# A one-layer Perceiver block on 8 cores: residual kept with features on the rows, and a softmax shift laid by VectorE under four score steps

## The edit

The residual of the tail is kept with the features on the rows (two blocks of 128 rows by 64 tokens), so that the output projections take the weight as the stationary operand and write what the next projection reads; no transpose stands between them, and one copy or addition by VectorE does. Sums of squares over the features, which ScalarE's accumulation gave before, are now products of the squares with a column of ones, one for each half of the rows. The mean of the residual is gathered in a PSUM column by narrow products. The fillers in the tail are fewer, and the masks of both small layers are laid earlier. One expert's part goes to ScalarE as before, but the third instead of the fourth.

In the cross attention the value bias is added to the attention's output on VectorE, the product for it (project_bias) goes, and the residual enters the output's bank by a product with the identity (project_x). The shift of the second seven steps is computed once (the item H, ahead of step 7), copied to SBUF, and for steps 10 to 13 laid into their banks by a VectorE copy of 128 by 1024 elements (128x512 for step 13) in place of the two matmuls. Two additions of sums move ahead of step 7, and the item B moves behind the last additions. The centring of one small weight moves into the first small layer on VectorE.

```diff
...
-          ("A", 4), ("SHIFT", 1), ("P", 6), ("S", 7), ("S", 8), ("P", 7), ("A", 5), ("A", 6), ("S", 9), ("S", 10), ("P", 8),
-          ("P", 9), ("S", 11), ("S", 12), ("A", 7), ("P", 10), ("P", 11), ("A", 8), ("A", 9), ("B",), ("S", 13), ("A", 10),
-          ("A", 11), ("A", 12), ("A", 13), ("P", 12), ("P", 13)]
+          ("A", 4), ("SHIFT", 1), ("H", 7), ("P", 6), ("A", 5), ("A", 6), ("S", 7), ("S", 8), ("P", 7), ("S", 9), ("S", 10), ("P", 8),
+          ("P", 9), ("S", 11), ("S", 12), ("A", 7), ("P", 10), ("P", 11), ("A", 8), ("A", 9), ("S", 13), ("A", 10),
+          ("A", 11), ("A", 12), ("A", 13), ("B",), ("P", 12), ("P", 13)]
...
+LAID = [10, 11, 12, 13]
...
+        x_ps, mean_ps = bank[0][:, 0:P], bank[0][0:NQ, P:P + 1]
+        qk_ps, sl_ps = bank[1], banks[:, 4:8]
+        v_ps = [bank[4][:, 4 * NQ + i * GL * DH:4 * NQ + (i + 1) * GL * DH] for i in range(2)]
+        ss_ps = [bank[5][:, 4 * NQ + i:4 * NQ + i + 1] for i in range(2)]
+        a_ps, ss2_ps = bank[6][:, 4 * NQ:5 * NQ], bank[3][:, 0:1]
...
-            pool.wait_ge(src_ready, 1)
-            pool.tensor_scalar(a[:], x1[:], a_scale[:], None, ALU.mult).then_inc(a_ready, 1)
-            pool.wait_ge(means_ready, 2)
-            pool.wait_ge(src_ready, 2)
-            pool.tensor_scalar(x1a[:], a1[:], mean_sum[:, 1:2], None, ALU.subtract).then_inc(pool_step, 1)
-            pool.wait_ge(pool_step, 2)
-            pool.tensor_tensor(x1a[:], x1a[:], x1[:], ALU.add).then_inc(x1a_ready, 1)
-            pool.wait_ge(means_ready, 3)
-            pool.wait_ge(src_ready, 3)
-            pool.tensor_scalar(x2[:], x2c[:], mean_sum[:, 2:3], None, ALU.add).then_inc(x2_ready, 1)
+            pool.wait_ge(ht_ready, 1)
+            pool.tensor_tensor(a_t[:], x1_t[:], a_scale[:].unsqueeze(1).to_broadcast([P, DC, NQ]), ALU.mult).then_inc(a_ready, 1)
...
-            def score(s):
+            def shift(s):
...
+                slot_taken(("S", s))
+                n, r = len(tiles(k)), rows(tiles(k)[0])
+                for w in range(2):
+                    half = slice(w * NQ, (w + 1) * NQ)
+                    out = s_banks(s)[w][0:r, 0:2 * P * n].rearrange("p (j m) -> p j m", j=n)
+                    m = spread[half, c].rearrange("p j m -> p (j m)")
+                    ins = pe.matmul(out, ones[half, 0:r], m.unsqueeze(1).to_broadcast([NQ, n, 2 * P]), start=True, stop=True,
+                                    skip_group_check=True)
+                if s == NK:
+                    ins.then_inc(shift_full, 1)
...
+            def score(s):
+
+                c, k = STEPS[s]
+                if s in LAID:
+                    pe.wait_ge(laid, LAID.index(s) + 1)
+                elif s == NK:
+                    pe.wait_ge(shift_kept, 1)
+                else:
+                    shift(s)
...
-            def project_bias():
-                pe.wait_ge(bias_ready, 1)
-                pe.wait_ge(o_ready, 1)
-                for i, part in enumerate((bv_wo_hi, bv_wo_lo)):
-                    pe.matmul(out_ps[:, 0:DM + 1], ones[:], part[:], start=False, stop=True, skip_group_check=True)
+            halves = [slice(f * NQ, (f + 1) * NQ) for f in range(2)]
+
+            def project_x():
+
+                pe.wait_ge(xbo_centred, 1)
+                pe.wait_ge(p_ready, 2 * LAST_OF[0] + 2)
+                for f in range(DC):
+                    pe.matmul(x_ps[:, f * NQ:(f + 1) * NQ], x_bo[0:NQ, f * P:(f + 1) * P], ident[0:NQ, 0:NQ], start=(f == 0),
+                              stop=True, skip_group_check=True)
 
             def project_out(c):
                 pe.wait_ge(o_ready, c + 1)
-                for f in range(2):
-                    ins = pe.matmul(out_ps[f * NQ:(f + 1) * NQ, 0:DM], o_n[:, c, :], wo[:, c, :],
+                pe.wait_ge(wo_centred, 1)
+                for f in range(DC):
+                    ins = pe.matmul(x_ps[:, f * NQ:(f + 1) * NQ], wo[:, c, f * P:(f + 1) * P], o_n[:, c, :],
                                     start=False, stop=True, skip_group_check=True)
                 if c == DC - 1:
                     ins.then_inc(out_full, 1)
+
+            def mask_scores(i):
+
+                pe.matmul(sl_ps[:, i, 0:4 * NQ], ident_b[:], mask_b[:].unsqueeze(1).to_broadcast([P, 4, NQ]),
+                          start=True, stop=True, skip_group_check=True)
+
+            def add_mean(mean_at, src):
+
+                for e in range(2):
+                    ins = pe.matmul(mean_ps, src(e), wo_mean[:, mean_at, e:e + 1], start=False, stop=True, skip_group_check=True)
+                return ins
...
+            def sum_squares(out, start):
+                for c in range(DC):
+                    for tok in halves:
+                        ins = pe.matmul(out[tok], squared[:, c], ones[:, 0:1].bitcast(F32), start=(start and c == 0), stop=True,
+                                        skip_group_check=True)
+                return ins
...
+            pe.wait_ge(p_ready, 2 * LAST_OF[2] + 2)
+            mask_scores(0)
+            mask_scores(1)
             keep_clock(2)
             project_out(1)
-
-            def turn_rows(n, src):
-
-                keep_clock(2)
-                pe.wait_ge(src_ready, n)
-                for c in range(DC):
-                    ins = pe.transpose(turn_ps[:, c * NQ:(c + 1) * NQ], src[0:NQ, c * P:(c + 1) * P], ident[0:NQ, 0:NQ])
-                ins.then_inc(h_full, 1)
+            mask_scores(2)
+            mask_scores(3)
 
             for L in range(2):
                 n = L + 1
-                turn_rows(n, (x1, a1)[L])
-
+                src = (x1_t, a1_t)[L]
+                sl = sl_ps[:, :, L * 2 * NQ:(L + 1) * 2 * NQ]
                 pe.wait_ge(wlat_ready, 2 if L == 0 else 4)
-                keep_clock(1)
                 pe.wait_ge(ht_ready, n)
-                for at, out, full in ((slice(0, QKH), qk_ps, qk_full), (slice(QKH, QKV), v_ps, v_lat_full)):
-                    for e in range(DC):
-                        for f, tok in enumerate(halves):
-                            ins = pe.matmul(out[tok, 0:at.stop - at.start], h_t[:, e, :], w_lat[L][:, e, f, at],
-                                            start=(e == 0), stop=(e == DC - 1))
-                    ins.then_inc(full, 1)
-
-                if L:
-                    pe.wait_ge(el_ready, 2)
-                for i in range(2 * GL):
-                    pe.matmul(sl_ps[:, i, :], ident_b[:], mask_b[:].unsqueeze(1).to_broadcast([P, 2, NQ]),
-                              start=True, stop=True)
-                keep_clock(6)
+                for e in range(DC):
+                    for f, tok in enumerate(halves):
+                        ins = pe.matmul(qk_ps[tok, 0:QKH], src[:, e, :], w_lat[L][:, e, f, 0:QKH],
+                                        start=(e == 0), stop=(e == DC - 1))
+                ins.then_inc(qk_full, 1)
+                pe.wait_ge(squared_ready, n)
+                sum_squares(ss_ps[L], False).then_inc(ss_full, 1)
+                for e in range(DC):
+                    for f, tok in enumerate(halves):
+                        ins = pe.matmul(v_ps[L][tok], src[:, e, :], w_lat[L][:, e, f, QKH:QKV],
+                                        start=False, stop=True, skip_group_check=True)
+                ins.then_inc(v_lat_full, 1)
+
+                if L == 0:
+
+                    for c in range(DC):
+                        ins = pe.matmul(a_ps, ones[:].bitcast(F32), squared[:, c], start=False, stop=True, skip_group_check=True)
+                    ins.then_inc(a_full, 1)
+                    keep_clock(2)
...
+                else:
+
+                    pe.wait_ge(wo_centred, 2)
+                    for e in range(2):
+                        for f in range(DC):
+                            pe.matmul(x_ps[:, f * NQ:(f + 1) * NQ], wo_lat_c[:, e, f * P:(f + 1) * P], ol_t[:, e * NQ:(e + 1) * NQ],
+                                      start=False, stop=True, skip_group_check=True)
...
-                keep_clock(3, bank[1])
+
+                if L == 0:
+                    add_mean(0, lambda e: o_n[:, e, :])
+                else:
+                    add_mean(1, lambda e: ol_t[:, e * NQ:(e + 1) * NQ])
+                keep_clock(1, bank[1])
                 pe.wait_ge(oln_ready, n)
                 pe.transpose(ot_ps[:, 0:P], ol_n[:].rearrange("p h d -> p (h d)"), ident).then_inc(ol_turned, 1)
                 keep_clock(1, bank[1])
                 pe.wait_ge(olt_ready, n)
-                pe.wait_ge(wo_centred, 2 + L)
+                if L:
+                    pe.wait_ge(wo_centred, 3)
                 for e in range(2):
-                    for tok in halves:
-                        ins = pe.matmul(att_ps[tok, 0:DM], ol_t[:, e * NQ:(e + 1) * NQ], wo_lat[L][:, e, :],
-                                        start=(e == 0), stop=(e == 1))
-                ins.then_inc(att_full, 1)
-
-            turn_rows(3, x2c)
-            keep_clock(3)
+                    for f in range(DC):
```

(194 more changed lines are left out.)

63 lines of the change are left out of this document (24 added, 39 removed).

## The computation

```python
# x (8, 64, 256), ctx (8, 1601, 256); all float32
x = x + cross_attention(layernorm(x), ctx, ctx)   # 16 heads of 16, biases, softmax over 1601
def attn_block(h):                                # h = layernorm(x)
    h = h + global_latent_attn(rmsnorm(h) * w1)   # 16 heads, 4 kv heads, rope, qk-norm, causal over 64
    h = h + local_gqa_attn(rmsnorm(h) * w2)       # the same form with other weights
    return h
x = x + attn_block(layernorm(x))
def ffn(h):                                       # h = layernorm(x)
    p = softmax(h @ router_w.T + router_b)        # 8 experts
    e = argmax(p)
    return (h @ expert_w[e].T + expert_b[e]) * max(p)
x = x + ffn(layernorm(x))
```

## Where the time went without the edit

| | |
|---|---|
| device time, three runs | 93.76, 101.14, 101.67 us |
| the profiled execution's own time | 93.97 us |
| its span, slowest of 8 cores | 92.2 us (90.7 to 92.2) |
| TensorE (PE) busy in the span | 82.5 us, 89% |
| VectorE (DVE) busy | 51.0 us, 55% |
| ScalarE (ACT) busy | 39.8 us, 43% |
| GpSimd (POOL) busy | 32.5 us, 35% |
| score steps of the second half of the heads | from about 47 to 61 us of the span |
| serial tail | from about 60.4 us to the end |

### Its profile

One profiled execution on the slowest core, in us unless ns is written; L12 is line 12 of the kernel. 1 busy time (PEld: TensorE's weight loads), 2 busy tenths in 40 slices (PEclk: granted clock), 3 DMA queues, 4 the chain that ended last, 5 costly groups with the idle time before them and its releaser, 6 DMA issues.

```text
span 92.2 us, 2474 instructions; the slowest of 8 cores (90.7 to 92.2 us)
## 1 busy us (share of the span) xinstructions
PE 82.5 (89%) x1032; PEld 57.5 (62%) x1032; DVE 51.0 (55%) x107; ACT 39.8 (43%) x94; POOL 32.5 (35%) x54
## 2 busy tenths in 40 slices
PE   5999578979999999999998999979989998999970
PEld 1375347748888887997867989644444363545420
DVE  0347175777667505697779999263612352235810
ACT  5147197942332266628208556205641363123020
POOL 7000000399995009686607995000400330012000
PEclk9999999999999999999999999999999999999997
DMA  2979899999730000000000000000000000000001
GB/s 22 315 175 241 274 322 299 235 241 328 249 142 0 0 0 7 0 0 7 0 7 7 4 7 0 7 0 0 7 0 0 0 0 0 7 0 0 0 0 28
DMA packets 3099, 6.76 MB, mean 73 GB/s; under 512 B 328, under 2 KB 1936, under 8 KB 2960
## 3 DMA queue, kind: packets, MB, share of 16 engines
q1 hardware_dynamic: 3088, 6.60, 26.0%
HBM read 6.53 MB, written 0.07 MB: 72 GB/s over the span
## 4 chain that ended last, share of the span: by engine, by line
PE 62%; DVE 15%; DMA 9%; ACT 6%; issue 3%; SPq 2%; DVEq 0%
PE banks L477 11%; DMA raw<-ctx_dram 9%; PE banks L563 8%; PE banks L577 5%; PE banks L413 4%; PE banks L750 4%; PE banks L599 4%; DVE maxima L965 4%; PE banks L559 4%; PE banks L733 2%; PE banks L722 2%; PE banks L529 2%; PE banks L516 2%; PE banks L686 2%; PE banks L463 2%
## 5 line engine op out<-in xcount | busy, mean ns | idle before, releaser
L393 POOL TENSOR_TENSOR p_sum<-probs 128x256 f32<-128x256 f32 x22 | 15.9, 753 | 12.9 <-ACT probs L845 11.1
L965 DVE TENSOR_REDUCE maxima<-banks 128x2 f32<-128x896 f32 (+4 forms) x11 | 15.1, 1369 | 7.8 <-PE banks L529 5.2
L845 ACT ACTIVATE probs<-banks 128x512 f32<-128x512 f32 (+1 forms) x28 | 13.7, 571 | 12.7 <-PE banks L563 12.7
L413 PE MATMUL banks<-ident_b 128*128 128x512 bf16 x39 | 11.3, 382 | 0.0
L563 PE MATMUL banks<-qb_hi,k_lo 64*128 64x256 f32 (+1 forms) x52 | 8.0, 277 | 0.0
L563 PE MATMUL banks<-qb_lo,k_hi 64*128 64x256 f32 (+1 forms) x52 | 8.0, 277 | 0.0
L563 PE MATMUL banks<-qb_hi,k_hi 64*128 64x256 f32 (+1 forms) x52 | 8.0, 276 | 0.0
L577 PE MATMUL banks<-probs,v 128*32 128x128 f32 (+1 forms) x208 | 7.5, 276 | 0.4 <-ACT probs L845 0.2
L477 PE MATMUL banks<-wv_hi,ctx_hi 128*128 128x256 f32 (+1 forms) x26 | 7.8, 300 | 0.0
L808 ACT ACTIVATE v<-banks 128x512 f32<-128x512 f32 (+1 forms) x7 | 4.0, 568 | 8.0 <-PE banks L477 7.9
L477 PE MATMUL banks<-wv_lo,ctx_hi 128*128 128x256 f32 (+1 forms) x26 | 7.3, 282 | 0.0
(11 more groups left out here) (178 smaller groups left out, 162.7 us busy)
## 6 DMA issues: line engine op xcount, KB each, us to landing
ew<-expert_w_dram SPq DMA_DIRECT2D x1, 2048.0 KB, 15.1
raw<-ctx_dram SPq DMA_DIRECT2D x1, 450.0 KB, 9.0
raw<-ctx_dram SPq DMA_DIRECT2D x2, 224.0 KB, 4.8
raw<-ctx_dram SPq DMA_DIRECT2D x1, 448.0 KB, 8.1
lqkv<-l_wqkv_dram SPq DMA_DIRECT2D x1, 384.0 KB, 9.1
with_wk<-with_wk_dram SPq DMA_DIRECT2D x1, 263.5 KB, 2.9
raw<-ctx_dram SPq DMA_DIRECT2D x1, 256.0 KB, 3.2
wq<-wq_dram SPq DMA_DIRECT2D x1, 256.0 KB, 8.3
```

What stands on the lines that cost most here:

```text
L393: pool.tensor_tensor(p_sum[n // 2 % PS][w][:], at[:, 0], at[:, 1], ALU.add).then_inc(psum_ready, 1)
L413: pe.matmul(idle, what[:], what[:].unsqueeze(1).to_broadcast([P, 4, P]), start=True, stop=True)
L845: act.activation(probs[s % PR][w][0:r, 0:n].rearrange("p t m -> p (t m)"), s_banks(s)[w][0:r, 0:n * 2 * P], ACT.Exp, scale=DH ** -0.5).the ...
L965: dve.tensor_reduce(out, src[:, :, 0:at.stop - at.start], AX.X, ALU.max).then_inc(m_taken, 1)
```

## Measured

The edit cost 8.2% of the run time.

The changed kernel takes 100.87 us (median, 100.46 to 101.94); the ratio to the kernel before is 1.082, interval 1.063 to 1.101. It is slower by 8%, where 89.5 us was forecast. (Two of the first four executions of the kernel before took about 101 us; the ratio compares its lower level, near 93.5 us, and sixteen later executions took 93.2 to 96.8 us, median 93.68.)

The account below looks back on a forecast made before the run. TensorE's pace was taken to bound the cross attention's second half, a serial chain the tail. Gains of 1.1 us (stage) and 3.3 us (tail), 4.4 us together, off 93.97 us gave 89.5 us, range 87.5 to 97.

Parts of the forecast that it names:

- strongest way to the other side: Tail and score steps: fewer fillers drop the clock to 1.2 GHz, late VectorE copies add 2 us; 96.5 us, slower 0.04.
- The rival for the clock: Score stage, posed with the follow-up runs: TensorE's pause while VectorE lays shifts lets the clock go; no chance given.
- the score stage gains 1.1 us: Cross attention: 1.6 us of shift matmuls go, 0.5 us comes back elsewhere, 1.0 us of new waiting; net gain 1.1 us.
- the seams of the tail shorten: Tail, between projections: one copy replaces addition, transposes and copy; gains 0.9 us at first and second seam, 0.8 at third.
- the projection takes 0.5 us with 64 columns: Tail output projections: 1.11 us with 257 columns becomes 0.5 with 64, twice, and 0.3 us less for the first.
- The later head scale: Tail, two layers: new work on the chain, about 0.8 us together with the sums of squares ahead of the experts.

## Looking back

### Why the prediction was wrong

**The main cause is the clock, and the prediction had it only as its strongest way to the other side.** The change took most of the filler matmuls (matmuls whose result nobody reads, there to keep TensorE busy) out of the serial tail and made the real products narrow (64, 32 or 1 column), and the clock granted to TensorE fell from 2.4 to 1.2 GHz for eight of the 40 slices of the span, from about 72 us to 92 us. With 14 of the 23 dropped fillers put back and nothing else the changed kernel took 94.70 instead of 100.87 us and kept the clock at 1.0 on all cores. With fillers taken out of the kernel before, and nothing else, that slowed by 4.3% and its clock fell on most cores. Both ways the fillers decide. It is no chance of the execution either: all eight executions without the fillers, of the changed kernel and of the same with every shift laid by TensorE, took 100.25 us or more, and all seventeen with the fillers back took 94.92 us or less. Whether the narrow products add to the fall was not tried. The prediction reckoned the tail from durations at the full clock, gave 4% to a slower kernel and priced the fall at 5 us of matmuls, which ended at 96.5 us. What it cost was more, 6.2 us by the time of the kernel. On the slowest core the chain from the first small layer's output projection to the end took 24.8 us (71.73 to 96.57), before 18.2 us (71.15 to 89.31): 20.5 of the 24.8 us ran at half rate, and there almost all of the chain is TensorE's. And the clock is not the whole miss: with the clock held the changed kernel still took 94.70 us, 5.2 us above the forecast of 89.5, by the steps below. The range, 87.5 to 97 us, was also said to hold the like of the kernel before's second level near 101 us, which it does not reach. The Trainium skill ("TensorE: Matmul & The Clock Gate", "What's actually happening") says that "the default state is throttled, and activity releases the throttle" and that the gate has only two states, half and full rate. On the two states this trace agrees, with 1.00 and 0.50 and nothing between except in stretches that hold the change itself. On activity the fillers' return agrees, but on core 1 of the changed kernel the clock fell after TensorE had been busy for 6.9 of the 8 us from 62 to 70 us.

**The rival for the clock fell.** TensorE's pause in the score stage (3.87 us busy of 5, 16 us ahead of the fall) was another possible reason. With the shifts laid by TensorE the pause went (4.79 of 5) and the clock still fell, at 100.29 us; with the fillers back the pause stayed and the clock held.

**The step "the score stage gains 1.1 us" failed in sign.** From the shift's spreading to the last output product the stage took 16.84 us, before 15.42: 1.4 us lost. 0.8 us of it is the laying by VectorE: eight matmuls worth 1.7 us went, and the copies of 1.23 us each (the estimate had said over 1.2) had to be done in VectorE's fixed order, between the sums of the first half and each other. On the chain of the slowest core this reads so:

```profile
50.54 1.23 DVE banks L1145
51.77 0.47 DVE o_rec L1054
...
53.71 0.71 DVE banks L1145
54.42 0.42 issue
54.84 1.22 DVE banks L1145
56.06 0.04 issue
56.10 0.97 PE banks L582 x12
```

For 5.5 us VectorE's row of work, not TensorE's, sets the pace. The size of a copy was estimated well; 1.0 us of waiting had been allowed for all of them, and what was missed is that three of them and the finishing of the sums stand one behind the other. By the time of the kernel, the laying costs 1.2 us with the fillers back (94.70 with it, 93.53 without) and 0.6 us without them (100.87 and 100.29). The other 0.6 us of the stage stays when the laying is gone. That stretch holds the new order of the items: the step's shift is asked for first and TensorE waits 0.5 us for it, where before it did a value product in that wait; and the residual's product with the identity and the first output projection (0.59 + 0.59 us) stand now behind the last sums, where the bias product and its projection took 0.43 + 0.58 us. The prediction had expected 0.5 us back from that pair; it costs 0.2 us more. No run undid the order alone, so how the 0.6 us divides between these two is read and not shown.

**The step "the seams of the tail shorten" held, its size partly.** At the full clock the seam behind the first small layer took 0.54 us instead of 1.28, a gain of 0.74 where 0.9 was forecast; the identity product with the scaled residual (0.45 us) now fills it. With the fillers back, two of them (0.43 us) stand in that seam too, and it takes 0.88 us. There the three seams take 0.65, 0.88 and 0.64 us, before 1.25, 1.28 and 1.61: 2.0 us gained where 2.6 were forecast.

**The step "the projection takes 0.5 us with 64 columns" failed.** It took 1.10 us for eight passes, as before with 257 columns (1.11); the first output projection took 0.66 us, before 0.65. Turning the product round made the weight matrix the stationary operand, 128 columns wide instead of 64, and its load takes longer:

```profile
L789 PE MATMUL banks<-ol_t,wo_lat 128*128 128x64 f32 x8 | 1.1, 281 | 0.2 <-ACT ol_t L958 0.2
...
L789 PEld LDWEIGHTS banks<-ol_t,wo_lat 128*128 128x128 f32 x8 | 1.0, 191 | 0.5 <-ACT ol_t L958 0.5
```

against, in the kernel before:

```profile
L733 PE MATMUL banks<-wo_lat,ol_t 128*64 128x257 f32 x16 | 2.2, 393 | 0.3 <-ACT ol_t L890 0.3
...
L733 PEld LDWEIGHTS banks<-wo_lat,ol_t 128*64 128x64 f32 x16 | 1.0, 136 | 1.4 <-ACT ol_t L890 1.1
```

A pass of few columns takes 1.10 / 8 = 138 ns, and TensorE's weight loads fill 1.0 us of that 1.1. In the same tail eight passes of 32 columns over a stationary operand of 64 columns take 0.26 us, 33 ns each. So it reads as if what was saved in columns is spent in loads. But the products with 64 stationary columns also go to two halves of the rows in turn, and no run changed the width alone, so this cause is read and not shown. The Trainium skill ("TensorE: Matmul & The Clock Gate", "LDWEIGHTS (loading the stationary operand)") has the time of a load grow with its columns, P / 1.2 ns for P columns, by which 64 more would take 53 ns, an estimate; the trace agrees in the step, 191 - 136 = 55 ns, while each load as a whole is some 84 ns above that formula. The three projections had been counted for 1.5 us of gain and gave none.

**Where the tail's gain went.** With the fillers back and the laying undone the tail took 26.72 us, before 27.29: 0.6 us gained, where 3.3 were forecast. The seams gave 2.0 us, and the projections' 1.5 us never came. On the other side stand the narrow products for the mean behind each small attention (0.2 us longer there, twice), the sums of squares ahead of the experts (0.23 us), the experts themselves, between which the products for the mean stand (0.4 us), and the last sum over the experts, which now takes in the residual as a fourth piece (0.57 + 0.58 + 0.43 + 0.45 = 2.03 us, before 0.57 + 0.58 + 0.45 = 1.60). The later head scale, which had been counted too, did not come: from the end of the first small layer's query and key product to the operation that makes its keys there are 1.66 us, before 1.67. So without its two harmful parts the change is a wash: 93.53 us, ratio 0.9996.

The whole adds up: 6.2 us for the fillers, 1.2 us for the laying by VectorE, and nothing for the rest, where the 0.6 us that the score stage still loses and the 0.6 us that the tail wins cancel.

### What to carry to other kernels

A filler matmul that stands in a wait costs little (two of them made a seam of 0.54 us one of 0.88) and may be the reason why everything behind it runs at full rate (6.2 us here): when a change shortens a serial tail and drops its fillers, price the whole rest of the tail at the lower clock as a likely case, and put the fillers back before judging the change. In products of few columns count the weight loads too: here a quarter of the moving columns gained nothing (1.10 us, before 1.11) when the stationary operand got twice as wide in exchange. Moving work to an engine with idle time helps only if its place in that engine's own order lets it be done in time; add up what stands in its row between the event that allows it and the one that needs it.

### What the runs showed of the hardware

The clock fell with TensorE busy and without a long pause. On core 1 of the changed kernel it was busy for 6.9 of the 8 us from 62 to 70 us, and the clock fell at 70.5 us; on the slowest core the longest pause between 62 us and the fall was 0.5 us. Core 1 of the kernel before with fewer fillers was busy for only 5.3 us of the same 8 and kept the full clock until 78.3 us. So the busy share in the profile did not put these two in the order in which they fell. Nor is that order one of the kernels: in the same execution of the kernel before with fewer fillers three other cores fell first at 63.3 to 64.5 us, for 3.4 us each. What tells them apart was not tried.

The fall also differs from core to core in one execution with the same program. In the changed kernel one of the eight fell at 79.3 us and the others between 68.9 and 72.1, and it ended 5 us ahead of them (93.4 against 98.2 to 99.4 us). In another execution one core kept the full clock and ended at 91.1 us, while five ended at 94.2 to 94.7 us with 0.960 to 0.962 and two at 98.7 us with 0.894 and 0.896.
